# Attention kernel on one core: period regrouped around four projections, statistics eleven chunks ahead, three outputs taken by ScalarE and GpSimd

**Profiler page.** How to read it: one execution, slowest core, us unless ns; L and a number is a source line. 1 busy time by engine, 2 the same in 40 slices (tenths; PEclk the granted TensorE clock), 3 DMA queues, 4 the chain that set the end, 5 groups by cost and what they waited for, 6 DMA issues and landing times.

```text
span 1419.4 us, 24709 instructions
## 1 busy us (share of the span) xinstructions
PE 1250.4 (88%) x10100; PEld 422.5 (30%) x10100; DVE 946.8 (67%) x1152; ACT 273.7 (19%) x550; POOL 540.1 (38%) x956
## 2 busy tenths in 40 slices
PE   0689899899998989899899998989899898998996
PEld 0333233232332323233232332323233232323321
DVE  4356766767767576766757767576776757776555
ACT  3211122120221201122120122212122120122210
POOL 1215245161623515244261624515244261524513
PEclk9789999999999999999999999999899999999998
DMA  9821857849486684847848496684848748495436
GB/s 249 211 60 52 275 149 211 248 118 285 119 251 195 181 246 120 273 131 237 238 121 277 115 268 171 200 246 119 268 119 254 222 128 269 124 276 154 125 113 238
DMA packets 83169, 271.66 MB, mean 191 GB/s; under 512 B 16752, under 2 KB 16752, under 8 KB 83056
## 3 DMA queue, kind: packets, MB, share of 16 engines
q1 hardware_dynamic: 42096, 135.82, 36.4%
q10 hardware_dynamic: 40960, 134.25, 28.9%
HBM read 135.79 MB, written 134.22 MB: 190 GB/s over the span
## 4 chain that ended last, share of the span: by engine, by line
PE 74%; DVE 15%; issue 3%; ACT 3%; DMA 2%; SPq 1%; ACTq 0%; POOL 0%; DVEq 0%
PE ps_p L580 36%; PE ps_ring L634 19%; PE ps_S L604 9%; DVE xT L748 8%; PE ps_ring L621 4%; DVE bn L735 4%; DVE X L771 4%; DMA bv_all<-in_L_conv_bv_dram 2%; PE ps_misc L591 2%; ACT k_rows L421 2%; PE ps_ring L614 1%; PE ps_misc L550 1%; PE ps_misc L544 1%; ACT q_rows L426 1%; SPq L219 0%
## 5 line engine op out<-in xcount | busy, mean ns | idle before, releaser
L580 PE MATMUL ps_p<-X,W_fold 32*128 32x512 f32 x4096 | 547.2, 651 | 3.8 <-POOL W_fold L307 3.0
L771 DVE TENSOR_TENSOR X<-ps_ring,X 128x1024 f32<-128x1024 f32 x246 | 301.2, 1224 | 366.5 <-PE ps_ring L634 366.5
L328 POOL TENSOR_SCALAR X<-X,scale_a,beta 128x1024 f32<-128x1024 f32 x256 | 302.7, 1202 | 167.2 <-issue 167.2
L748 DVE STREAM_TRANSPOSE xT<-X 128x1024 f32<-128x1024 f32 x256 | 309.2, 1227 | 37.9 <-PE ps_S L604 37.8
L735 DVE BATCH_NORM_STATS2 bn<-X 128x6 f32<-128x512 f32 x512 | 316.0, 669 | 20.8 <-DMA X<-in_x_dram 13.3
L634 PE MATMUL ps_ring<-q_rows,VK 64*32 64x512 f32 x3936 | 287.4, 643 | 9.7 <-DVE X L771 8.8
L604 PE MATMUL ps_S<-xT,kT 128*64 128x512 f32 x1024 | 271.6, 621 | 14.4 <-ACT kT L434 11.0
L580 PEld LDWEIGHTS ps_p<-X,W_fold 32*128 32x128 f32 x4096 | 196.4, 196 | 265.0 <-issue 243.3
L283 POOL TENSOR_SCALAR e<-bn 128x32 f32<-128x32 f32 x32 | 7.3, 228 | 452.4 <-ACT neg_mean L368 452.4
L604 PEld LDWEIGHTS ps_S<-xT,kT 128*64 128x64 f32 x1024 | 53.7, 137 | 211.3 <-issue 141.2
L634 PEld LDWEIGHTS ps_ring<-q_rows,VK 64*32 64x32 f32 x3936 | 45.6, 108 | 192.2 <-issue 113.0
(11 more groups left out here) (70 smaller groups left out, 400.3 us busy)
## 6 DMA issues: line engine op xcount, KB each, us to landing
X<-in_x_dram SPq DMA_DIRECT2D x496, 256.0 KB, 5.1
out_dram<-X ACTq DMA_DIRECT2D x496, 256.0 KB, 4.4
X<-in_x_dram ACTq DMA_DIRECT2D x16, 256.0 KB, 12.0
out_dram<-X SPq DMA_DIRECT2D x16, 256.0 KB, 5.1
X<-in_L_conv_Wv_dram SPq DMA_DIRECT2D x1, 1024.0 KB, 27.1
bv_all<-in_L_conv_bv_dram SPq DMA_DIRECT2D x1, 256.0 KB, 27.6
X<-in_L_conv_Wq_dram SPq DMA_DIRECT2D x1, 128.0 KB, 3.9
X<-in_L_conv_Wk_dram SPq DMA_DIRECT2D x1, 128.0 KB, 6.1
```

The source lines that it names most:

```text
L328: nc.gpsimd.tensor_scalar(xs, xs, scale_a1[p % 2][:, g:g + 1], beta[p % 2][:, g:g + 1], ALU.mult, ALU.add).then_inc(s_res, 1)
L580: mm = nc.tensor.matmul(ps_p[:, r, :], W_fold[r * Q:(r + 1) * Q, g, :], X[p % 2][r * Q:(r + 1) * Q, g, h * TN:(h + 1) * TN], start=(g == 0 ...
L748: nc.vector.transpose(xT[n % XTS][:, :, :].rearrange("p e (g j) -> p e g j", j=Q), xs)\
L771: nc.vector.tensor_tensor(y, out_banks(p, g), y, ALU.add).then_inc(s_done, 1)
```

**Timings so far.**

| | before |
|---|---|
| time, median of 3 runs | 1419.72 us (1418.86 to 1420.25) |
| the profiled execution's own time | 1421.16 us |
| its span | 1419.4 us |
| TensorE (PE) busy | 1250.4 us, 88% |
| VectorE (DVE) busy | 946.8 us, 67% |
| GpSimd (POOL) busy | 540.1 us, 38% |
| ScalarE (ACT) busy | 273.7 us, 19% |
| DMA read and written | 271.66 MB, mean 191 GB/s |
| `project` L580, 4096 matmuls | 547.2 us |
| `output` L634, 3936 matmuls | 287.4 us |
| `sum_pair` L604, 1024 matmuls | 271.6 us |

**Task.**

```python
xn  = group_norm(x)                       # 32 groups of 16 channels
q   = einsum('bcn,dc->bdn', xn, Wq) + bq  # D = 64
k   = einsum('bcn,dc->bdn', xn, Wk) + bk
v   = einsum('bcn,oc->bon', xn, Wv) + bv
vk  = einsum('bcn,bdn->bcd', v, k)
out = einsum('bcd,bdn->bcn', vk, q)
y   = x + (gamma * out + xn)
```

**Change tried.** A step of the second half now has four projections, an output, two pairs and a second output. The second half's k is transposed and its pairs are summed at the end of the same period, with the last output, the next image's mean product and its variance product between them. The first half has the output ahead of its two projections. Outputs 8, 10 and 12 are copied by ScalarE out of PSUM into the buffer of k (`take_out`) and added by GpSimd (`add_taken`). One of the two q copies goes to VectorE. `product_vk` takes the bias of v as one more term of its sum, works on two column halves of the array with 256 columns each, and writes `ps_S`; VectorE and ScalarE copy it to `VK`. VectorE takes eleven chunks of statistics ahead as before, placed otherwise, and its transposes are all in the period of their image. GpSimd takes seven residuals before the deviations instead of six. The load of Wv waits for six eighths of the first image. Left out of the diff are bookkeeping of semaphores and longer removed stretches, which stand in the kernel above.

```diff
     EARLY = 4
     SLOTS0 = (G - EARLY) // 2
-    SLOTS1 = G // 2
+    FOURS = G // 4
+    LEFT = 11
+    BY_ACT = (8, 10, 12)
     x_v = x.rearrange("b (g j) h w -> b g j (h w)", j=Q)
...
+            sp.wait_ge(s_x[0][PARTS - 3], R * 16)
             sp.dma_start(Wv_nat, Wv.rearrange("(o p) c -> p o c", p=P)).then_inc(s_wv, 16)
             sp.dma_start(bv_all[:, :], bv.rearrange("(a n) -> a n", a=1).to_broadcast([P, C])).then_inc(s_small, 16)
...
-                pool.wait_ge(s_taken, MISC["mean", p, b] + 1)
+                pool.wait_ge(s_msum, p * BATCHES + b + 1)
                 nc.gpsimd.tensor_scalar(by_half(e), spreads, 2.0 / TN, 1.0, ALU.mult, ALU.mult).then_inc(s_dev, 1)
                 nc.gpsimd.tensor_copy(by_half(d2), means).then_inc(s_dev, 1)
+                pool.wait_ge(s_taken, MISC["mean", p, b] + 1)
...
+            def add_taken(p, g):
+                pool.wait_ge(s_res, p * G + g + 1)
+                pool.wait_ge(s_tmp, acts_before(p, g + 1))
+                xs = X[p % 2][:, g, :]
+                nc.gpsimd.tensor_tensor(xs, k_rows[:, :, :].rearrange("p i m -> p (i m)"), xs, ALU.add)\
+                    .then_inc(s_sum, 1)
...
             for p in range(IMAGES + 1):
                 first, tail = p == 0, p == IMAGES
                 if not first:
-                    for g in range(0, 6):
+                    for g in range(0, 7):
                         residual(p - 1, g)
                 if not tail:
                     deviations(p, 1)
@@ -349,13 +385,16 @@
                     pool.wait_ge(s_table, (p + 1) * BATCHES)
                     scaled_deviations(p)
                 if not first:
-                    for g in range(6, 11):
+                    for g in range(7, 12):
                         residual(p - 1, g)
                 if not tail:
                     ksum_times_beta(p)
                 if not first:
-                    for g in range(11, G):
+                    for g in range(12, G):
                         residual(p - 1, g)
+                    for g in range(G):
+                        if by_act(p - 1, g):
+                            add_taken(p - 1, g)
                 if p + 1 < IMAGES:
                     deviations(p + 1, 0)
                     fold(p + 1, 0)
...
                     .then_inc(s_taken, 1)
-            def bias_of_v(p):
+            def vk_copies(p):
                 at_least(act, s_ring, R * HALVES * G * p)
-                act.wait_ge(s_taken, MISC["ksum", p] + 1)
-                nc.scalar.activation(VK[:, :], bv_all[:, :], ACT.Copy, scale=ksum_col[:, :]).then_inc(s_kbv, 1)
...
+                act.wait_ge(s_prod, p + 1)
+                for e in range(2):
+                    nc.scalar.activation(VK[e * D:(e + 1) * D, C // 2:C], ps_S[D:P, 0:C // 2],
+                                         ACT.Copy, scale=gamma_col[D:P, :]).then_inc(s_VKa, 1)
+            def take_out(p, g):
+                act.wait_ge(s_ring, R * HALVES * (p * G + g + 1))
+                act.wait_ge(s_misc, MISC["kT", p + 1, 0, FILLS - 1] + 1)
+                at_least(act, s_sum, acts_before(p, g))
+                nc.scalar.activation(k_rows[:, :, :].rearrange("p i m -> p (i m)"),
+                                     ps_ring[:, :, :].rearrange("p h n -> p (h n)"), ACT.Copy).then_inc(s_tmp, 1)
             def sum_taken(p):
                 act.wait_ge(s_S, 2 * pair_no(p + 1, 0, 0))
                 nc.scalar.activation(ST[:, :], ps_S[:, :], ACT.Copy).then_inc(s_ST, 1)
             def store(p, c, groups):
-                act.wait_ge(s_done, p * G + (c + 1) * PART)
+                results_done(act, p, c)
                 for r in groups:
                     act.dma_start(rows(out_v, p, c, r), part(p, c, r)).then_inc(s_y[c], 16)
...
@@ -468,15 +520,7 @@
                 first, tail = p == 0, p == IMAGES
                 stores = not first and not tail
                 if not first:
...
+                    vk_copies(p - 1)
                 if not tail:
                     mean_taken(p, 1)
                     variance_taken(p, 1)
@@ -488,29 +532,41 @@
                     store(p - 1, 1, (2, 0, 3, 1))
                 if not tail:
                     bias_taken(p)
+                    ksum_taken(p)
                     k_out(p, 0, 0)
-                    ksum_taken(p)
                     k_out(p, 0, 1)
...
                     kT_taken(p, 0, 0)
                 if stores:
                     store(p - 1, 2, (2, 0, 3, 1))
-                    store(p - 1, 3, (2, 0, 3, 1))
                 if not tail:
                     kT_taken(p, 0, 1)
                 if stores:
-                    store(p - 1, 4, (2, 0, 3, 1))
-                    store(p - 1, 5, (2, 0, 3, 1))
+                    for g in range(SLOTS0 + 2, G):
+                        if by_act(p - 1, g):
+                            take_out(p - 1, g)
+                        if g % PART and g < G - 1:
+                            store(p - 1, g // PART - 1, (2, 0, 3, 1))
+                if first:
+                    for c in range(CC):
+                        act.wait_ge(s_wt, 2 + c)
+                        nc.scalar.activation(WvT[:, c, :], ps_ring[:, c % 2, :], ACT.Copy).then_inc(s_wc, 1)
+                if not tail:
+                    k_out(p, 1, 0)
+                    k_out(p, 1, 1)
+                    kT_taken(p, 1, 0)
+                if stores:
+                    store(p - 1, PARTS - 2, (2, 0, 3, 1))
                 if p + 1 < IMAGES:
                     mean_taken(p + 1, 0)
+                if not tail:
+                    kT_taken(p, 1, 1)
+                    q_out(p)
                 if stores:
-                    store(p - 1, 6, (2, 0, 3, 1))
+                    store(p - 1, PARTS - 1, (2, 0, 3, 1))
                 if p + 1 < IMAGES:
                     variance_taken(p + 1, 0)
+                if not tail:
+                    sum_taken(p)
                 if tail:
                     for c in range(PARTS):
                         store(p - 1, c, (2, 3))
...
-                nc.tensor.matmul(ps_misc[:, 0:P], all_n[:, :], ksum_rows[:, :], start=True, stop=True)
-                nc.tensor.matmul(ps_misc[:, P:P + 1], ksum_rows[:, :], all_n[:, 0:1], start=True, stop=True)\
+                nc.tensor.matmul(ps_misc[:, 0:P], all_n[:, :], ksum_rows[:, :], start=True, stop=True)\
                     .then_inc(s_misc, 1)
             def project(p, h, g):
...
@@ -597,7 +655,9 @@
                 if i % FILL == 0:
                     pe.wait_ge(s_taken, MISC["kT", p, h, i // FILL] + 1)
                 if (h, i) == (0, 0):
-                    at_least(pe, s_ST, p)
+                    at_least(pe, s_VKd, 2 * p)
+                    at_least(pe, s_VKa, 2 * p)
                 pe.wait_ge(s_tr, n + 1)
                 k = kT[fill_no(p, h, i // FILL) % KTS]
                 for e in range(2):
...
+                pe.wait_ge(s_krows, p + 1)
+                pe.wait_ge(s_bvn, 1)
+                for b in range(2):
+                    nc.tensor.matmul(ps_S[b * D:(b + 1) * D, 0:C // 2], ksum_rows[:, b * D:(b + 1) * D],
+                                     bv_all[:, b * C // 2:(b + 1) * C // 2], start=True, stop=False,
+                                     tile_position=(0, b * D))
                 for t in range(CC):
-                    last = nc.tensor.matmul(ps_ring[:, 1, :], SC[:, t, :], WvT[:, t, :], start=(t == 0),
-                                            stop=(t == CC - 1))
+                    pe.wait_ge(s_SC, p * CC + t + 1)
+                    for b in range(2):
+                        last = nc.tensor.matmul(ps_S[b * D:(b + 1) * D, 0:C // 2], SC[:, t, b * D:(b + 1) * D],
+                                                WvT[:, t, b * C // 2:(b + 1) * C // 2], start=False,
+                                                stop=(t == CC - 1), tile_position=(0, b * D))
                 last.then_inc(s_prod, 1)
             def output(p, g):
                 if g == 0:
-                    pe.wait_ge(s_VK, p + 1)
-                    pe.wait_ge(s_q, half_no(p + 1, 0))
+                    pe.wait_ge(s_qa, p + 1)
+                    pe.wait_ge(s_qb, p + 1)
+                    pe.wait_ge(s_VKd, 2 * (p + 1))
+                if g == G // 2:
+                    pe.wait_ge(s_VKa, 2 * (p + 1))
                 if g >= out_depth(p):
-                    pe.wait_ge(s_done, p * G + g - out_depth(p) + 1)
+                    ring_free(pe, p, g - out_depth(p))
                 banks = out_banks(p, g)
                 for r in range(R):
                     for h in range(HALVES):
...
@@ -641,12 +713,6 @@
             variance_product(0, 0)
             for p in range(IMAGES + 1):
                 first, tail = p == 0, p == IMAGES
...
                 if not tail:
                     project(p, 0, 0)
                 if not first:
@@ -657,47 +723,60 @@
                 if not first:
                     product_vk(p - 1)
                 if not tail:
```

(162 more changed lines are left out.)

62 lines of the change are left out of this document (11 added, 51 removed).

**Outcome.** The edit saved 2.5% of the run time.

The changed kernel takes 1382.27 us (median of 4 runs, 1379.0 to 1391.65) against 1419.85 us (median of 4 runs, 1418.86 to 1420.25) before; the ratio is 0.9747, with an interval of 0.9698 to 0.9796. The profiled execution took 1380.4 us.

A forecast was written before the change was run, and what follows sets the result against it. TensorE, busy for 88% of the span, was taken to bound the kernel; a net gain of about 2.4 us in each of fifteen steady periods, 36 us, gave 1383 us, 8 times in 10 between 1352 and 1414.

The forecast's parts named there:

- 4.6 us in each period for the two: Second half: removing the 3.2 us statistics wait and slow projections behind it (3.4 us for 2.0) gains about 4.6 us.
- Predicted gain from the product with Wv, 1.4 us in each period: VK product: eight matmuls, 3.7 us, become five steps on two array halves, estimated 2.3 us; 1.4 us less per image.
- Predicted gain of 0.8 us from the column product for the bias and four changes between operations: TensorE, each image: the column product for the bias and four changes between operations go, about 0.8 us removed.
- Predicted gain at the middle boundary, 1.3 us, with q on VectorE: Middle boundary: q goes through VectorE while ScalarE copies k, shortening TensorE's wait by an estimated 1.3 us.
- Predicted cost of the last transposes, 3.5 us: Second half's end: VectorE transposes of 1.2 us against matmul pairs of 1.06 us, behind statistics, add about 3.5 us of waits.
- Predicted cost of GpSimd's queue, a wait of 1.5 us and a slow clock: GpSimd folds weights at the boundary, then seven residuals before deviations; variance product waits about 1.5 us, then a slow clock.
- Predicted cost of the VK copies and the first fold, 0.7 us: Each image: the VK copies and the first fold add about 0.7 us more.
- its way to the other side: GpSimd's queue and late last store: each period's first half waits 3 us longer, clock falling, 1428 us; slower given 0.15.
- ScalarE and GpSimd off the path: ScalarE's three copies and GpSimd's three additions were claimed to lie off the path; no cost counted.
- Little at the start: Start of the kernel: little gain claimed, since the first load still ends late.
- The sum: Net about 2.4 us in each of fifteen steady periods, 36 us, and little at the start, giving 1383 us.

The follow-up runs named there:

- the last load freed: Changed kernel without the store of chunks 14 and 15 of images 0 to 14, the next load there waiting for results alone: 1309.96 us.

**Why the prediction was right, and where its terms were not.**

The forecast was 1383 us, faster by 36 us, and 1382.3 was measured. The direction and the main gain held. Several sizes did not, and they cancelled: that the number came out within 1 us is luck.

**Main cause.** In each second half TensorE stood for 3.2 us, waiting for VectorE's statistics of the next image, and ran two projections in 2.8 to 3.8 us instead of 2.0 behind that. The prediction took 4.6 us in each period for the two. The change puts the products that need the statistics behind the last output, with the copies of k made under TensorE's work. That part alone, put into the old kernel, takes it from 1419.9 to 1376.8 us, 43 us, more than the whole change. The wait for the statistics fell there from 44.8 to 4.0 us in the steady periods, and to 10.6 us in the changed kernel. The change without its late products was not run, so what the new steps would give by themselves is open. The condition is ScalarE's order: with the late products alone, and the copies of k behind four DMA issues, the kernel took 1427.0 us, with a new wait of 5.0 us.

**Predicted gain from the product with Wv, 1.4 us in each period.** Its size was right, 3.7 to 2.3 us. That it lies on the path was wrong in the steady periods: the output behind it waits for the load, and the kernel with the product done twice took not 2.3 us more in each period but 17 us less in all. Behind the last image, where no load is awaited, the stretch from the folding to the first output is 3.9 us shorter (8.6 to 4.7 us); before, the product ran slow there (5.4 us) behind a wait of 1.2 us for VectorE.

**Predicted gain of 0.8 us from the column product for the bias and four changes between operations.** The column product was a row of 0.28 us. No run takes the rest by itself, so its size stays open.

**Predicted gain at the middle boundary, 1.3 us, with q on VectorE.** The wait for k there barely changed, 1.87 to 1.71 us, but what stands behind it runs at full speed: the transposes take 0.6 us instead of 1.1, and the output behind them, which took 1.96 us in most periods, now stands elsewhere and takes 1.09. From the start of the seventh output to the first projection it is 6.4 us before and 3.4 after; an output of 1.0 us and the two products of the bias, 0.6 us, have moved away or gone, so about 1.4 us are won. The size was right, but hardly any of it comes from the wait that was named. Why the clock stays up there no run shows. Two waits of the old kernel that the prediction did not name went as well, 0.6 us for VectorE's result before the seventh output and 0.5 us for k at the end of each period.

**Predicted cost of the last transposes, 3.5 us.** 1.8 us were measured (27.5 us in 15 periods), about half; the 0.7 us for kT were there before.

**Predicted cost of GpSimd's queue, a wait of 1.5 us and a slow clock.** It did not come: TensorE reaches the variance product late, because it has waited for VK. With the last load freed it was 0.44 us, with no slow matmuls behind it, so it was over-sized even there.

**Predicted cost of the VK copies and the first fold, 0.7 us.** This is the term that failed most. What it names is of that size: with the last load freed, the wait for VK is 0.2 us and that for the first fold 0.6 us. But in the changed kernel the wait for VK is 3.6 us (50.4 us in 14 periods), with two projections of 2.7 to 3.8 us for 2.00 behind it in all of them and an output of up to 1.96 us for 1.09 in nine. VectorE takes the last result of an image only behind statistics and a transpose; so the last store and the next image's last load come late, and the VK copies stand behind the statistics of that load. With that store left out, and the load waiting for the results alone, the kernel takes 1310.0 us, 72 us less. With the last result two operations earlier, and all work kept, it takes 1343.0 us. The prediction had named a late last store only in its way to the other side, where it and GpSimd's queue made each period 3 us longer, and had it at nothing in the sum.

**ScalarE and GpSimd off the path.** Right: with all results back on VectorE the kernel takes 1382.2 us, the same. An addition takes 2.35 us on GpSimd against 1.22 on VectorE (with one operand in PSUM there), while GpSimd's one-input residuals of the same shape take 1.21. The Trainium skill, GPSIMD Engine Reference, section Engine selection, says that GPSIMD is about twice as slow in two-input operations and near line rate with one input; the trace agrees, with a ratio of 1.93 for the first and half the time of its own two-input operation for the second.

**"Little at the start".** Wrong by 10.8 us. The biases, for which VectorE waits, still land late (at 39.8 us before, 40.4 after), so the later load of Wv gives nothing there. 5.5 us are won up to the first projection of the second half: the transposes of Wv, with a wait of 3.6 us among them, no longer stand before it. The other 5.3 us are won in the first image's second half, where a wait of 2.9 us for the statistics, now gone, and one of 1.5 us for k had slow matmuls behind them. How the 10.8 us split among the parts of the change was not run; with the late products alone in the old kernel the first folding came 7.7 us earlier.

**The sum.** In the profiled executions, steady periods gave 1.7 us each instead of 2.4, 25.8 us in all instead of 36; the start gave 10.8 and the end 4.0 us, for which the sum had nothing. That is how the forecast came out nearly exact with wrong parts.

That slow matmuls follow a wait is the clock: in the changed kernel the granted clock is 0.55 over the 5.7 us behind a wait of 3.67 us, nearly all of it at the lower of its two levels (1.2 of 2.4 GHz), and 1.00 behind that. With the product done twice the wait is 1.40 us at the same place, and the clock stays at 1.00. Two projections take up to 3.80 us behind a wait and 2.00 us elsewhere, nearly the ratio of the levels. The Trainium skill, TensorE: Matmul & The Clock Gate, section What's actually happening, says that "the default state is throttled, and activity releases the throttle"; the traces agree, as the clock is back at 1.00 once TensorE has worked on.

**What to carry to other kernels.**

When a wait is moved, follow each engine's own order at the new place: the queue that fed the old place in time (here ScalarE's copies, behind DMA issues) can be the next wait. In a ring of buffers the last result of one item starts the last load of the next but one; two operations of 1.2 us each that are off TensorE's path, statistics and a transpose, were worth 39 us where they stood ahead of that result. And price each gain as the smaller of what is removed and what the next wait leaves.

**What the runs showed of the hardware.**

- Doing 2.3 us of TensorE's work twice in each period made the kernel faster, 1382.3 to 1365.7 us: TensorE did it while it would have waited, and the mean granted clock rose from 0.961 to 0.981.
- The length of a wait alone did not tell what followed: in the changed kernel an output behind a wait of 3.62 us took 1.09 us (the projections behind it were slow), and one behind 3.17 us took 1.96 us. In the kernel before, the granted clock was 0.50 in the 3 us behind a wait of 1.87 us for k.
- Four DMA issues of 256 KB in a row hold ScalarE's queue for 1.8 to 4.1 us (2.5 to 3.0 in the median of a run), and copies whose data are ready stand behind them; a copy that was ahead of them runs on meanwhile.
- The changed kernel's periods, the first and the last aside, vary from 80.7 to 85.1 us with the last load's landing, and its runs by 12.7 us; with that load freed nearly all these periods are 77.9 us, and the runs lie within 2.8 us.
